# A cross-attention and FFN kernel: FFN two slots nearer to its attention, a batch's VectorE chain in one slot, x2 transposed in fp32

## The edit

The lag goes from 5 slots to 3, and SLOTS falls from 23 to 21. x2 is no longer split before its transpose: TensorE transposes it once in fp32, ScalarE copies the high half of a pair out of PSUM, VectorE subtracts it for the low half. turn_x2 now handles batch n-2 and stands in the middle of the early hidden sum (or behind the early LAST), still ahead of turn_o. On VectorE norm_x of batch n-2 follows make_c, and then the normalizers, head_out, statistics, centring, the early low half, the residual and its statistics of batch n-1 run in one slot. Preparing queries of the last group moves to the first slots; values are copied a group at a time.

```diff
-FFN_LAG = 5
+FFN_LAG = 3
...
-        x2p = sb("x2p", [128, 2, 2, D], F16)
...
                 f, j = divmod(n, FG)
                 if j == 0 and f >= 2:
                     pe.wait_ge(x2T_ready, f - 1)
-                pe.wait_ge(x2_high, n + 1)
-                pe.wait_ge(x2_low, n + 1)
-                for part in range(2):
-                    last = pe.transpose(pX[:, f % 2, part, S * j:S * (j + 1)], x2p[:, n % 2, part], ident16[:, :])
-                last.then_inc(x2_turned, 1)
-
-            def ffn(f, m):
+                pe.wait_ge(x2_ready, n + 1)
+                pe.transpose(pX[:, f % 2, S * j:S * (j + 1)], x2[:, n % 2], ident[:, :]).then_inc(x2_turned, 1)
+
+            def ffn(f, m, units=range(FU)):
 
                 at = SUMS.index((f, m))
-                if at >= FB:
+                if at >= FB and units[0] == 0:
...
-                for u in range(FU):
+                for u in units:
...
-                last.then_inc(ffn_sums, 1)
+                if units[-1] == FU - 1:
+                    last.then_inc(ffn_sums, 1)
...
                     weigh(n - 1)
-                if 0 <= n - 4 < B:
-                    turn_x2(n - 4)
                 if k == 3 and g + 2 < NG:
                     turn(g + 2, 0)
                 for f, m in early:
-                    ffn(f, m)
+                    if m == LAST:
+                        ffn(f, m)
+                    else:
+                        ffn(f, m, range(FU // 2))
+                if 0 <= n - 2 < B:
+                    turn_x2(n - 2)
+                for f, m in early:
+                    if m < LAST:
+                        ffn(f, m, range(FU // 2, FU))
                 if 0 <= n - 1 < B:
                     turn_o(n - 1)
...
-            def x2_take_high(n):
-                act.wait_ge(x2_ready, n + 1)
-                if n >= 2:
-                    act.wait_ge(x2_turned, n - 1)
-                act.copy(x2p[:, n % 2, 0], x2[:, n % 2]).then_inc(x2_high, 1)
+            def x2T_take_high(f):
+                act.wait_ge(x2_turned, FG * (f + 1))
+                if f >= 2:
+                    act.wait_ge(ffn_sums, sums_to(f - 2, LAST // 2 - 1))
+                act.copy(x2T[:, f % 2, 0], pX[:, f % 2]).then_inc(x2T_high, 1)
...
-                decay(n + 1, range(NH))
+                decay(n + 1, range(NH // 4))
+                if (n - FFN_LAG) % FG == 0 and 0 <= n - FFN_LAG < B:
+                    x2T_take_high((n - FFN_LAG) // FG)
+                decay(n + 1, range(NH // 4, NH // 2))
                 for f, m in ffn_of_slot(n)[0]:
                     high(f, m)
-                if 0 <= n - 3 < B:
-                    x2_take_high(n - 3)
+                decay(n + 1, range(NH // 2, NH))
...
             def take_x2T(f):
-                dve.wait_ge(x2_turned, FG * (f + 1))
-                if f >= 2:
-                    dve.wait_ge(ffn_sums, sums_to(f - 2, LAST // 2 - 1))
-                dve.tensor_copy(x2T[:, f % 2], pX[:, f % 2]).then_inc(x2T_ready, 1)
+                dve.wait_ge(x2T_high, f + 1)
+                dve.tensor_tensor(x2T[:, f % 2, 1], pX[:, f % 2], x2T[:, f % 2, 0], ALU.subtract).then_inc(x2T_ready, 1)
...
+                norm_x(n - 2)
                 if (n - FFN_LAG) % FG == 0 and 0 <= n - FFN_LAG < B:
                     take_x2T((n - FFN_LAG) // FG)
-                q_at = q_statistics(n + 3 * GB)
+                q_at = q_statistics(n + 3 * GB) if n < GB else None
                 if behind:
                     at = normalizer_1(n - 1)
-                if n >= 1:
-                    norm_q(n + 3 * GB - 1)
-                if behind:
                     at = normalizer_2(n - 1, at)
-                residual(n - 2)
-                if behind:
                     at = normalizer_3(n - 1, at)
-                norm_x(n - 3)
-                if behind:
+                    if n in (GB + 1, GB + 2):
+                        norm_q(2 * n + 2)
+                        norm_q(2 * n + 3)
                     head_out(n - 1, at)
-                if 0 <= n - 2 < B:
-                    x_at = x_statistics(n - 2)
-                if behind:
                     at = h_statistics(n - 1)
-                q_moments(n + 3 * GB, q_at)
-                if 0 <= n - 2 < B:
-                    x_moments(n - 2, x_at)
+                if n < GB:
+                    q_moments(n + 3 * GB, q_at)
                 if behind:
                     h_moments(n - 1, at)
+                    h_centred(n - 1)
                 for f, m in early:
                     low(f, m)
                 if behind:
-                    h_centred(n - 1)
+                    residual(n - 1)
+                    x_at = x_statistics(n - 1)
+                    x_moments(n - 1, x_at)
...
-            def x2_take_low(n):
-                pool.wait_ge(x2_high, n + 1)
-                pool.tensor_tensor(x2p[:, n % 2, 1], x2[:, n % 2], x2p[:, n % 2, 0], ALU.subtract).then_inc(x2_low, 1)
...
             for n in range(SLOTS):
+                g, k = divmod(n, GB)
                 mask(n + 2)
-                if n < 2:
-                    take_values(n + 2)
-                take_values(n + GB)
-                if 0 <= n - 3 < B:
-                    x2_take_low(n - 3)
-                q_scale(n + 3 * GB)
-                if 0 <= n - 2 < B:
-                    x_scale(n - 2)
+                if k == 2 and g + 1 < NG:
+                    take_values(g + 1)
+                if n == GB:
+                    q_scale(3 * GB, GB)
                 if 0 <= n - 1 < B:
                     h_scale(n - 1)
+                    x_scale(n - 1)
...
```

More of the change, by code:

```diff
@@ L110, in xattn_ffn @@
         ident = sb("ident", [128, 128])
-        ident16 = sb("ident16", [128, 128], F16)
         gate_rows = sb("gate_rows", [2 * NH, 3 * D])
@@ L176, in xattn_ffn @@
         pO = ps("pO", [128, 4, S])
-        pX = ps("pX", [128, 2, 2, TOK], F16)
+        pX = ps("pX", [128, 2, TOK])
         pF = [ps(f"pF{i}", [128, 2, TOK], F32) for i in range(FB)]
@@ L228, in xattn_ffn @@
         x2_ready = sem("x2_ready")
-        x2_high = sem("x2_high")
-        x2_low = sem("x2_low")
         x2_turned = sem("x2_turned")
+        x2T_high = sem("x2T_high")
         x2T_ready = sem("x2T_ready")
@@ L372, in weigh @@
             def weigh(n):
-                pe.wait_ge(vals_ready, n + 1)
+                pe.wait_ge(vals_ready, n // GB + 1)
                 if n >= 1:
@@ L767, in norm_x @@
                 if n >= 2:
-                    dve.wait_ge(x2_low, n - 1)
+                    dve.wait_ge(x2_turned, n - 1)
                 dve.tensor_scalar(x2[:, e], x1[:, n % XR], mv_x[:, e, 0:1], rs_x[:, e:e + 1],
@@ L921, in q_scale, with take_values @@
                                    minus_half[:, :].broadcast_to([128, count]), ALU.pow).then_inc(q_rstd, count)
[L923 to L931, removed]
+            def take_values(g):
+                pool.wait_ge(ctx_loaded[g], 16)
+                if g >= 2:
+                    pool.wait_ge(pv_ready, GB * (g - 1))
+                pool.tensor_copy(vals[:, g % 2, :, :, 0:DH].rearrange("p j h d -> p (j h) d"),
+                                 cs_in[:, GB * g:GB * (g + 1)].rearrange("p j (h d) -> p (j h) d", d=DH)).then_inc(vals_ready, 1)
             def mask(n):
@@ L965, in _ @@
                                pattern=[[-1, 128]], channel_multiplier=1).then_inc(ident_ready, 1)
-            pool.wait_ge(ident_ready, 1)
-            step(pool.tensor_copy(ident16[:, :], ident[:, :]))
             step(pool.memset(above[:, :], NEVER))
@@ L977, in _ @@
             take_values(0)
-            take_values(1)
             q_scale(2 * GB, GB)
             for n in range(SLOTS):
+                g, k = divmod(n, GB)
                 mask(n + 2)
-                if n < 2:
-                    take_values(n + 2)
-                take_values(n + GB)
-                if 0 <= n - 3 < B:
-                    x2_take_low(n - 3)
-                q_scale(n + 3 * GB)
-                if 0 <= n - 2 < B:
-                    x_scale(n - 2)
+                if k == 2 and g + 1 < NG:
+                    take_values(g + 1)
+                if n == GB:
+                    q_scale(3 * GB, GB)
                 if 0 <= n - 1 < B:
                     h_scale(n - 1)
+                    x_scale(n - 1)
 _INS = ['x', 'ctx_1024', 'L0_xattn_igate_w', 'L0_xattn_igate_b', 'L0_xattn_fgate_w', 'L0_xattn_fgate_b',
```

## The program it belongs to

```python
def cell(q, k, v):                      # per batch; q = layernorm(x), k = v = ctx
    ifg = concat([q, k, v]); ig = ifg @ igate_w.T + igate_b; fg = ifg @ fgate_w.T + fgate_b
    cs = cumsum(log_sigmoid(fg))
    log_D = where(lower_triangle, cs[:, None] - cs[None, :], -inf) + ig
    m = max(log_D, axis=-1)
    C = (qh @ kh.T) / sqrt(16) * exp(log_D - m)
    n = maximum(abs(C.sum(-1)), exp(-m))
    h = (C / (n + 1e-6)) @ vh
    return layernorm(h) * ln_scale
x = x + cell(layernorm(x), ctx, ctx)
h = relu(s0 * concat([y, -y]) @ W0) * 2     # y = layernorm(x)
h = relu(s1 * h @ W1) * 2
x = x + s2 * h @ W2
```

## Where the time went without the edit

| engine or group | busy us | share | instructions, mean ns |
|---|---|---|---|
| TensorE matmul | 106.1 | 84% | 1087 |
| VectorE | 103.7 | 82% | 347 |
| ScalarE | 78.1 | 62% | 226 |
| GpSimd | 62.3 | 49% | 137 |
| second FFN layer, matmuls (L438) | 30.3 | | 256, 273 |
| decay exponentials, ScalarE (L550) | 39.2 | | 128, 390 |
| cmat products, VectorE (L696) | 20.5 | | 32, 681 |
| low parts of hidden, VectorE (L790) | 20.9 | | 32, 679 |
| low part of x2, GpSimd (L960) | 6.8 | | 16, 427 |
| transposes of attention output (L387) | 6.8 | | 32, 295 |

### Its profile

The page is one execution under the profiler, slowest core; times in us unless marked ns, Lnnn a source line. Parts: engine busy times, 40 slices in busy tenths (PEclk is TensorE's granted clock), DMA queues, the critical chain, the costliest instruction groups (busy, mean ns, idle before and its releaser), DMA issues.

```text
span 126.8 us, 3302 instructions
## 1 busy us (share of the span) xinstructions
PE 106.1 (84%) x1087; PEld 74.3 (59%) x1087; DVE 103.7 (82%) x347; ACT 78.1 (62%) x226; POOL 62.3 (49%) x137
## 2 busy tenths in 40 slices
PE   4858697848987547999979999999999989898960
PEld 4857593423363224367656866767767767696940
DVE  5469958899989999785899799999999999847431
ACT  4022859972868977287958997889797352525110
POOL 6835030446585877827272855864841644520000
PEclk9999999996579985599999999999999999999997
DMA  2796229835752369500220991100100100110101
GB/s 86 208 244 158 44 52 274 252 65 215 284 171 41 65 222 286 162 0 0 48 40 21 315 334 62 44 5 0 41 0 0 46 0 0 49 44 0 41 5 41
DMA packets 13537, 12.56 MB, mean 99 GB/s; under 512 B 2112, under 2 KB 11728, under 8 KB 13520
## 3 DMA queue, kind: packets, MB, share of 16 engines
q1 hardware_dynamic: 12384, 12.00, 32.5%
q10 hardware_dynamic: 1136, 0.35, 1.1%
HBM read 9.99 MB, written 1.31 MB: 89 GB/s over the span
## 4 chain that ended last, share of the span: by engine, by line
POOL 36%; issue 28%; DVE 13%; PE 10%; ACT 7%; DMA 3%; POOLq 1%; DVEq 0%; ACTq 0%
POOL maxb L941 9%; POOL rs_x L910 7%; POOL rs_h L910 6%; PE pF L438 6%; POOL x2p L960 5%; ACT dmat L550 4%; DMA xs<-in_x 3%; POOL ve_x L909 2%; POOL ve_h L909 2%; PE pF L417 2%; POOL vals L931 2%; POOL rs_q L920 2%; PE pF L354 2%; DVE cmat L696 2%; DVE st_q L638 1%
## 5 line engine op out<-in xcount | busy, mean ns | idle before, releaser
L550 ACT ACTIVATE dmat<-maxb,aT 128x128 f32<-128x128 f32 x128 | 39.2, 390 | 0.4 <-DVE maxb L685 0.4
L438 PE MATMUL pF<-h,w 128*128 128x256 f16 x256 | 30.3, 273 | 0.0
L438 PEld LDWEIGHTS pF<-h,w 128*128 128x128 f16 x256 | 24.7, 98 | 2.6
L790 DVE SCALAR_TENSOR_TENSOR h<-pF,h 128x512 f16<-128x512 f32 x32 | 20.9, 679 | 5.9 <-ACT h L573 5.9
L573 ACT ACTIVATE h<-pF 128x512 f16<-128x512 f32 x32 | 18.0, 590 | 9.8 <-PE pF L438 9.8
L368 PE MATMUL pS<-q_heads,qcT 64*128 64x512 f32 x64 | 21.1, 703 | 1.7 <-DVE cmat L696 1.7
L696 DVE SCALAR_TENSOR_TENSOR cmat<-pS,dmat 128x512 f32<-128x512 f32 x32 | 20.5, 681 | 0.8 <-PE pS L368 0.7
L960 POOL TENSOR_TENSOR x2p<-x,x2p 128x128 f16<-128x128 f32 x16 | 6.8, 427 | 26.2 <-ACT x2p L565 26.2
L941 POOL TENSOR_SCALAR_AFFINE_SELECT maxb<-maxb 128x1024 f32<-128x1024 f32 x14 | 15.4, 1102 | 4.6 <-DMA maxb<-running_max 4.6
L380 PEld LDWEIGHTS pO<-cmat,vals 128*32 128x32 f32 x256 | 6.8, 118 | 11.6 <-issue 7.8
L380 PE MATMUL pO<-cmat,vals 128*32 128x128 f32 x256 | 11.6, 305 | 1.9 <-POOL vals L931 1.7
(11 more groups left out here) (93 smaller groups left out, 169.5 us busy)
## 6 DMA issues: line engine op xcount, KB each, us to landing
maxb<-running_max SPq DMA_DIRECT2D x14, 512.0 KB, 5.4
xs<-in_x SPq DMA_DIRECT2D x4, 256.0 KB, 5.8
q_heads<-qcT SPq DMA_DIRECT2D x32, 32.0 KB, 2.0
out<-outb SPq DMA_DIRECT2D x8, 128.0 KB, 1.8
cs_in<-in_ctx SPq DMA_DIRECT2D x3, 256.0 KB, 6.4
cs_in<-in_ctx ACTq DMA_DIRECT2D x1, 256.0 KB, 4.3
k_in<-in_L_ffn_k SPq DMA_DIRECT2D x1, 256.0 KB, 5.9
running_max<-max_row SPq DMA_DIRECT2D x4, 64.0 KB, 1.7
```

The source lines that it names most:

```text
L438: last = pe.matmul(bank[:, u], w1[:, k, columns], h1[:, k, part], start=(k == 0 and part == 0), stop=(k == FT - 1 and part == 1))
L550: last = act.activation(dmat[:, n % 2, h], maxb[:, g % 2, j, h], ACT.Exp, bias=aT[:, g % 2, j, h:h + 1], scale=-1.0)
L790: dve.scalar_tensor_tensor(out=hidden(f, m, 1), in0=ffn_place(f, m), scalar=0.0, in1=hidden(f, m, 0), op0=ALU.max, op1=ALU.subtract).then_ ...
```

## Timing with the edit

New time over old: 1.2338, so slower.

The changed kernel takes 159.65 us (median of 11 runs, 157.83 to 162.88) against 128.88 us for the kernel before (10 runs): a ratio of 1.2338, 95% interval 1.2283 to 1.2394. Some runs of either kernel fell in a slower state of the chip; the ratio goes by the fast runs alone, the medians are of all runs. The span of the profiled execution grows from 126.8 to 157.0 us.

The account below looks back on a forecast made before the run. VectorE was taken to bound the kernel's steady stretch. From 128.66 us, plus 28 for new slot costs, plus 4 for FFN work, less 12 for slack and 4 for the tail, it forecast about 145 us, range 130 to 155.

Parts of the forecast that it names:

- both mechanisms: New VectorE cost in each slot: about 1.1 us waiting for x2's transpose, about 0.9 us from serial chain and residual.
- 2.0 us of new cost in 14 slots: VectorE's attention slots: normalizer wait 1.1 us, serial links 0.6 us, residual's wait 0.3 us; in all 28 us.
- 4 us of FFN work drawn forward: Two slots of FFN work drawn ahead of the last attention would add about 4 us.
- 12 us of slack: Early slots, where VectorE already waits, may take back 12 us of the new cost.
- 4 us of tail: From the last normalizer to the end: took 21.7 us, would need about 18, so 4 us less.
- the serial chain: VectorE's head chain as six dependent steps, starting 0.20 us apart instead of 0.09: about 0.6 us, plus residual's 0.3 us.
- where the waits arise: First normalizer waits for fp32 transpose, every other slot half a hidden product, then turn_o: 1.1 us on average.
- The residual's wait: In its own slot the residual waits for GpSimd's power, not quite covered by centring and one low half: about 0.3 us.
- The lost interleaving: VectorE loses independent instructions between dependent links, those behind the residual included: about 0.6 us a slot.
- The fp32 transpose with its new split: Rival in the experiments: fp32 transposes and ScalarE's added copy cost the time, 138 us or more; no chance given.
- The lag: Rival in the experiments: drawing the FFN nearer costs; lag 4 keeps about half the loss, 140 us or more; no chance given.
- TensorE's clock: Rival in the experiments: a lower clock following from the nearer FFN costs; at lag 4 140 us or more; no chance given.

## Afterwards

### Why the prediction was wrong

The prediction had the direction and both mechanisms, and missed the time by 15 us: 145 us with a range up to 155, against 159.65 us. Its sum was 2.0 us of new cost in 14 slots, 28 us, plus 4 us of FFN work drawn forward, less 12 us of slack, less 4 us of tail.

**The main cause.** VectorE, which was all but saturated, was given two new costs in every slot of about one microsecond each. With only the serial chain put into the kernel before (head chain, centring, residual and its statistics of one batch in one slot; old x2 path, lag 5) the time was 147.0 against 128.72 us, 18.3 us more. With only the waits for x2 taken out of the changed kernel (turn_o ahead of turn_x2, and x2T taken after the centring) it was 142.95 us, and the span fell by 15.8 us. In the slots the two parts add up: from the first to the last first normalizer 76.9 us before, 94.2 with the chain alone, 108.9 after, 94.5 after without the x2 waits; 76.9 + 17.3 + 14.4 = 108.6. That they meet so closely is in part chance: the chain alone waits longer for GpSimd than the changed kernel without the x2 waits does (10.9 against 4.5 us in these slots) and lacks the FFN work that the shorter lag draws forward (79.0 against 82.8 us of VectorE's busy time). The slots that show both prices cleanly are six late ones, with 96 or 97 VectorE rows each time and a granted clock of 1.00: before, with the chain alone, changed without the x2 waits, and changed (stretch, then busy us and count of PE, PEld, DVE, ACT and POOL, clock, DMA share, GB/s):

```profile
72.70:101.35 28.65, 28.39 (x312) 19.56 (x310) 28.15 (x97) 22.30 (x68) 16.52 (x36) 1.00 0.19 62
82.51:118.23 35.72, 29.43 (x313) 19.37 (x314) 32.26 (x97) 22.16 (x65) 17.19 (x36) 1.00 0.13 42
83.06:118.40 35.34, 29.91 (x306) 19.65 (x306) 32.40 (x97) 23.03 (x67) 14.53 (x29) 1.00 0.15 49
90.89:132.77 41.88, 29.76 (x308) 19.74 (x307) 33.14 (x96) 22.51 (x66) 14.53 (x29) 1.00 0.06 20
```

**Right: where the waits arise.** It was forecast that the first normalizer would wait from the end of norm_x through the fp32 transpose, in every other slot half a hidden product, and turn_o, 1.1 us a slot. In the six late slots, removing these waits shortens the slot from 6.98 to 5.89 us: 1.09 us.

**Too small by a quarter: the serial chain.** It was put at 0.6 us of lost interleaving and 0.3 us of waiting for GpSimd, 0.9 us. With the chain alone the late slot went from 4.78 to 5.95 us, 1.17 us. The residual's wait was right there: 1.8 us in six slots, 0.3 each (over all sixteen slots it was 0.4 in the changed kernel, and 0.7 with the chain alone). The lost interleaving was the term put too small: the other 0.87 us against 0.6, of which 0.69 us is VectorE's busy time (28.15 to 32.26 us in six slots). The residual's wait with the chain alone, in the six late slots (total us, times, longest):

```profile
DVE x L750 <- POOL rs_h L904: 1.8, 6, 0.4
```

The Trainium skill, page "Perfetto Trace Analysis", section "Optimizing Scalar/DVE Operations", states that the write-acknowledging half of a VectorE instruction's recorded latency overlaps with the next instruction. The trace agrees where the next one is independent: before, a row that starts at 82.30 and lasts 0.17 us is followed by one at 82.39; in the changed kernel the dependent one starts at 105.25 behind a row of 105.04 and 0.17 us, after its end. The page "VectorE: DVE Perf Modes" of the Trainium skill, section "Rules for kernel authors", advises to minimize the count of chained operations and not their semaphores. Here the measurement differs, for small operands: the count stayed at 347 and the busy time rose by 10.9 us.

**The step that failed: slack that was to take back 12 us.** The prediction let early slots, "where VectorE already waits", swallow 12 us of the new cost. The place was right and the size was not: in the first six slots VectorE was idle for 4.75 us of 32.61 before (0.50 us of 28.65 in the six late ones), and in all fifteen for only 6.1 us. The first six slots before and after:

```profile
28.21:60.82 32.61, 27.03 (x234) 14.78 (x233) 27.86 (x93) 22.27 (x72) 22.16 (x47) 0.79 0.46 141
29.60:74.77 45.17, 32.83 (x287) 20.10 (x286) 33.62 (x105) 24.21 (x74) 18.34 (x34) 0.81 0.34 102
```

They grew by 12.6 us, 2.1 a slot, with work of the FFN drawn into them, and the other nine by 19.4 us, 2.2 a slot. What the slack gave back can be estimated as a remainder, if the late price holds in every slot: fifteen slots at 2.2 us (6.98 - 4.78) are 33.0 us, the work drawn forward is 3.4 us, and the slots grew by 32.0 us, so about 4.4 us came back and not 12. Part of that is not even slack: the five residuals in the six early slots, three of them stretched beside GpSimd's mask to 0.85 to 1.11 us, took 747 ns on average before, and 352 ns after. Of the miss of 15 us, 7.6 us are this term and 5.0 us are the price and the number of the slots, 33.0 against 28 us. The first normalizer, 1.4 us later than before, was in no term. Together, 33.0 + 3.4 - 4.4 - 3.2 (the tail) + 1.4 = 30.2 us, the difference of the spans. That the 32.0 us equal the forecast's 28 + 4 is chance.

**Right: the tail and what was drawn forward.** The tail was to shorten by 4 us and did by 3.2 (21.7 to 18.5 us). VectorE's busy time in it fell from 12.0 to 8.6 us: about 3.4 us of FFN work moved into the slots, where 4 was forecast.

**Rivals.** The fp32 transpose with its new split alone took 129.88 us, ratio 1.0134, 1.2 us over the 128.72 of the kernel before beside it. The lag: the kernel with lag 3 and the chain but no x2 waits was 4 us faster than the chain at lag 5. TensorE's clock: in the first half of the slots the granted clock is 0.83 in both kernels, and from 90 to 130 us of the changed kernel it is 1.00 while the slot is still 7 us. What part of a low clock elsewhere follows from the waits is not separated. A fourth kernel, with lag 4, the old interleaving and another place for x2's transpose, took 160.85 us through a ring of waits of its own and left the lag's own share without a direct measurement.

### What to carry to other kernels

Before letting slack absorb a cost, add up the bound engine's idle time in that stretch: here six early slots of 32.6 us held 4.75 us of it, where 12 us were to be absorbed. On two in-order engines, look at each place where one engine waits in mid-slot for a row of the other's same slot, and ask what the second engine will wait for next that stands behind it; moving one short transpose ahead of another, together with VectorE's read of x2T, was worth 15.8 us here. Interleaving steps of different batches on a saturated engine is time saved (the same 347 rows were busy for 103.7 us interleaved and 112.6 us with the chain alone), and relieving an engine that is not the limit (GpSimd, 62.3 to 52.2 us) bought nothing.

### What the runs showed of the hardware

A VectorE instruction that reads only SBUF and meets GpSimd's mask can be stretched until the mask ends. In the changed kernel norm_x, 0.34 us elsewhere, took 0.92 us beside a mask; VectorE's and GpSimd's rows of the timeline:

```profile
34.11 0.92 DVE L772 TENSOR_SCALAR x<-x,mv_x,rs_x 128x128 f32<-128x128 f32 x1
...
40.71 0.91 DVE L772 TENSOR_SCALAR x<-x,mv_x,rs_x 128x128 f32<-128x128 f32 x1
```

```profile
33.86 1.10 POOL L935 TENSOR_SCALAR_AFFINE_SELECT maxb<-maxb 128x1024 f32<-128x1024 f32 x1
...
40.45 1.10 POOL L935 TENSOR_SCALAR_AFFINE_SELECT maxb<-maxb 128x1024 f32<-128x1024 f32 x1
```

Both end within 0.1 us of the mask's end (34.96 and 41.55). The products that read PSUM were not stretched: 1.28 us for two at 95.52, beside a mask from 95.30 to 96.40. Over the kernel this is not where the added busy time comes from: the residual, stretched in the kernel before (mean 477 ns), takes 352 ns after, the query norm goes from 424 to 339 ns, and norm_x from 300 to 415 ns, 16 rows each.
